# A new order for layer 0's first sweep over the adjacency in a four-layer graph network

**Trace summary.** The page is one execution under the profiler, slowest core; times in us unless marked ns, Lnnn a source line. Parts: engine busy times, 40 slices in busy tenths (PEclk is TensorE's granted clock), DMA queues, the critical chain, the costliest instruction groups (busy, mean ns, idle before and its releaser), DMA issues.

```text
span 1259.8 us, 8811 instructions
## 1 busy us (share of the span) xinstructions
PE 1190.9 (95%) x3100; PEld 556.2 (44%) x3100; DVE 750.7 (60%) x822; ACT 617.5 (49%) x437; POOL 145.1 (12%) x92
## 2 busy tenths in 40 slices
PE   2789999999799999999999999999999999999998
PEld 1434444444344444444445444444444444444444
DVE  7789766112685765666647567777467666741123
ACT  2113000000788887797765778887527485810000
POOL 2464222010330000000001000000110000000000
PEclk9899999999799999999999999999999999999999
DMA  9999887887289779486699545554765755648871
GB/s 364 422 366 366 335 319 276 293 305 268 95 304 398 301 296 346 159 316 253 275 390 367 209 158 180 187 193 174 277 228 229 300 209 225 218 171 303 305 272 33
DMA packets 51226, 336.51 MB, mean 267 GB/s; under 512 B 5610, under 2 KB 10480, under 8 KB 10608
## 3 DMA queue, kind: packets, MB, share of 16 engines
q1 hardware_dynamic: 41616, 303.06, 64.0%
q10 hardware_dynamic: 9568, 32.91, 6.5%
HBM read 303.44 MB, written 32.51 MB: 267 GB/s over the span
## 4 chain that ended last, share of the span: by engine, by line
PE 83%; DVE 6%; issue 4%; POOL 3%; ACT 2%; DMA 2%; SPq 0%; DVEq 0%; ACTq 0%; POOLq 0%
PE main L1080 52%; PE chain L1080 27%; PE small L1087 2%; DMA tiles<-in_adj_dram 2%; DVE weights L1018 1%; DVE recips L1020 1%; POOL d L683 1%; PE small L1110 1%; DVE weights L1025 1%; POOL ln_rstd L673 1%; DVE recips L896 1%; POOL operand_b L689 1%; ACT recips L795 1%; PE small L1094 1%; ACT recips L796 1%
## 5 line engine op out<-in xcount | busy, mean ns | idle before, releaser
L1080 PE MATMUL main<-tiles,operand_b 128*128 128x512 f32 x792 | 348.2, 594 | 1.1 <-POOL operand_b L689 1.1
L1080 PE MATMUL chain<-tiles,operand_b 128*128 128x512 f32 x688 | 315.7, 605 | 16.6 <-POOL operand_b L689 16.6
L1080 PE MATMUL main<-tiles,operand_a 128*128 128x512 f32 x512 | 227.6, 597 | 3.5 <-issue 3.5
L1080 PEld LDWEIGHTS main<-tiles,operand_b 128*128 128x128 f32 x792 | 148.8, 191 | 178.9 <-issue 178.9
L1080 PEld LDWEIGHTS chain<-tiles,operand_b 128*128 128x128 f32 x688 | 132.5, 194 | 183.3 <-issue 183.3
L1018 DVE TENSOR_TENSOR weights<-tiles,recips 128x2048 f32<-128x2048 f32 x64 | 147.0, 2297 | 89.9 <-ACT recips L796 73.1
L1025 DVE SCALAR_TENSOR_TENSOR weights<-tiles,recips 128x2048 f32<-128x2048 f32 x64 | 148.0, 2313 | 72.5 <-ACT recips L805 72.5
L804 ACT ACTIVATE recips<-recips,radial 128x2048 f32<-128x2048 f32 x64 | 127.9, 1999 | 80.3 <-DVE recips L1020 75.7
L1080 PEld LDWEIGHTS main<-tiles,operand_a 128*128 128x128 f32 x512 | 97.1, 192 | 121.5 <-issue 121.5
L1020 DVE SCALAR_TENSOR_TENSOR recips<-weights,recips 128x2048 f32<-128x2048 f32 x64 | 146.7, 2292 | 2.2
L795 ACT ACTIVATE recips<-tiles,tiny 128x2048 f32<-128x2048 f32 x64 | 127.6, 1993 | 34.3 <-DVE weights L1025 33.4
(11 more groups left out here) (102 smaller groups left out, 583.0 us busy)
## 6 DMA issues: line engine op xcount, KB each, us to landing
tiles<-in_adj_dram SPq DMA_DIRECT2D x249, 1024.0 KB, 5.6
kept_weights<-weights ACTq DMA_DIRECT2D x29, 1024.0 KB, 7.6
weights<-kept_weights SPq DMA_DIRECT2D x29, 1024.0 KB, 4.8
weights<-in_adj_dram SPq DMA_DIRECT2D x9, 1024.0 KB, 6.5
out_dram<-scratch ACTq DMA_DIRECT2D x8, 256.0 KB, 2.3
x<-in_x_dram SPq DMA_DIRECT2D x1, 1536.0 KB, 24.1
x<-in_x_dram SPq DMA_DIRECT2D x1, 512.0 KB, 5.1
w_sb<-in_L_gnn_W_dram ACTq DMA_DIRECT2D x3, 64.0 KB
```

The source lines that it names most:

```text
L1080: last = nc.tensor.matmul(bank[:, :], operand_of[s.layer][:, B * s.j + b, :], moving[:, b, :], start=s.first and b == 0, stop=s.last and b ...
```

**Old kernel.**

| | before |
|---|---|
| median of 3 executions | 1258.23 us (1257.52 to 1261.98) |
| the profiled execution's own time | 1261.74 us |
| its span in the trace | 1259.8 us |
| TensorE busy | 1190.9 us (95%) |
| VectorE, ScalarE, GpSimd busy | 750.7, 617.5, 145.1 us |
| mean granted TensorE clock | 0.986 |
| moved by DMA | 336.51 MB, mean 267 GB/s |
| input panels 2 to 7 | bias matrix multiplication of 0.38 us each; panels 0 and 1 (and 3) 0.60 us |
| last tile of row 0 landed, first product began | 27.53 us, 39.73 us |

**Reference program.**

```python
def layer0(x, adj, W, b, gamma, beta):
    rowsum = adj.sum(axis=1)
    d_inv_sqrt = rsqrt(rowsum + 1e-06)
    adj_norm = adj * d_inv_sqrt[:, None] * d_inv_sqrt[None, :]
    out = adj_norm @ (x @ W + b)
    out = (out - out.mean(axis=0)) * rsqrt(out.var(axis=0) + 1e-05) * gamma + beta
    return relu(out)

def layer1(x, adj, W, b):
    x1 = swish(adj @ x @ W + b)
    return swish(adj @ x1 @ W + b)

# x is 4096 x 128, adj is 4096 x 4096, all float32; h = relu(layernorm(x)) before each layer
x = x + layer0(h, adj, ...)
x = x + layer1(h, adj, ...)
x = x + layer2(h, adj, ...)   # S @ (h @ W + b), S a function of adj, entry by entry
x = x + layer3(h, adj, ...)   # d3 * ((adj + I) @ (d3 * h)) @ W + b, d3 from the row sums + 1
```

**Patch.** The first sweep gets a planner of its own. x is loaded in four pieces instead of two. One input panel is made per row of tiles, at fixed places in the row. The products of row i's tiles begin with the one that needs the oldest panel, and the rest are spread over the tiles of the row; the product of the last tile (7, 7) comes after the fifth tile of the second sweep's first row. When seven of the eight tiles of a row are summed, the sum is halved (2048 to 1024 columns), and the eighth tile is added in two halves; for rows 0, 1 and 2 it is also loaded in two pieces. The fold writes to a bank of its own; ScalarE reads the row sums, scales the support panel block by block (128 columns) and makes the diagonals; GpSimd keeps only the power -1/2. The first product of a panel waits block by block. Layer 0's bias is added by GpSimd, not by a matrix multiplication. The layer norm's small buffers have 8 slots instead of 2.

```diff
+ROW_SUMS_BANK = ("main", 1)
...
-SUPPORTS_AT = (0, 0, 11, 12, 25, 34, 39, 46)
-BIAS_PARTS = 3
+LAST_ROW_AFTER = (L0, 0, 4)
+HALVED_VISITS = (NP - 1, 2 * NP - 1, 3 * NP - 1)
+X_PAIR_BEHIND_VISIT = {NP - 1: 1, 2 * NP - 1: 2, 4 * NP - 1: 3}
+FIRST_ROW = ("norm 0 norm 1", "scale 0 transpose 0", "scale 1 support 0", "transpose 1 support 1", "", "", "", "")
+INPUT_ORDERS = {0: ("norm",), 4: ("scale", "transpose"), 5: ("support",)}
+LN_SLOTS = 8
...
-    rows = [(i, j, False, j <= i or early_layer0(i, j)) for i in up for j in fresh_last(i, range(NP - 1, i, -1)) + [i]]
+    rows = [(i, j, False, j <= i or early_layer0(i, j)) for i in up
+            for j in ([0] if i == 1 else []) + fresh_last(i, range(NP - 1, i, -1))[:7 if i != 1 else 6] + [i]]
...
+    def first_sweep(self, rows):
+        inputs = [Step("panel", layer=IN, i=i, stages=list(STAGES[IN])) for i in range(NP)]
+        visit_of = {}
+        def run(orders):
+            words = orders.split()
+            while words:
+                what, i = words.pop(0), int(words.pop(0))
+                if what == "product":
+                    j = int(words.pop(0))
+                    self.product(visit_of[i, j], L0, i, j, "chain")
+                elif what == "degree_row":
+                    self.made["degree_row", i] = self.small("degree_row", i=i).e
+                else:
+                    assert inputs[i].stages[0][1] == what, (what, i)
+                    self.stage(inputs[i])
+        for i in range(NP):
+            if i == 0:
+                orders = FIRST_ROW
+            else:
+                todo = [f"product {i} 0", f"product {i - 1} {i - 1}"][::1 if i > 1 else -1]
+                todo += [f"product {i - 2} {i - 1}"] if i >= 2 and early_layer0(i - 2, i - 1) else []
+                todo += [f"product {i} {j}" for j in range(1, i)]
+                todo.insert(3, f"degree_row {i - 1}")
+                orders, given = [], 0
+                for n in range(NP):
+                    upto = -(-(n + 1) * len(todo) // NP) if n < NP - 1 else len(todo)
+                    upto = upto if n >= NP - 2 else min(upto, len(todo) - 1)
+                    inputs_now = [f"{what} {i + 1}" for what in INPUT_ORDERS.get(n, ()) if i + 1 < NP]
+                    orders.append(" ".join(todo[given:upto] + inputs_now))
+                    given = upto
+            for n, (_, j, _, _) in enumerate(rows[NP * i:NP * i + NP]):
+                v = len(self.visits)
+                self.visits.append(Step("visit", i=i, j=j))
+                visit_of[i, j] = v
+                s = self.emit("row_add", visit=v, i=i, n=n, last=n == NP - 1)
+                s.before = self.row_visit if n else None
+                self.row_visit = v
+                self.row_adds += n > 0
+                s.adds = self.row_adds
+                if n == NP - 1:
+                    self.emit("fold", i=i)
+                    self.emit("degrees", i=i, support=self.made["support", i],
+                              diag_free=self.made.get(("degree_row", i - 2), -1) + 1)
+                    self.made_by[L0, i] = ("scaled", i)
+                run(orders[n])
+        self.last_row = visit_of[NP - 1, NP - 1]
...
-            sp.dma_start(x[:, 0:2 * B, :], x_in[:, 0:2 * B, :]).then_inc(x_loaded[0], 16)
+            def load_x(pair):
+                pair_blocks = slice(2 * B * pair, 2 * B * pair + 2 * B)
+                sp.dma_start(x[:, pair_blocks, :], x_in[:, pair_blocks, :]).then_inc(x_loaded[pair], 16)
+            load_x(0)
             for s in steps:
                 if s.kind == "load":
                     v = visits[s.visit]
-                    if s.visit == X_REST_AT:
-                        sp.dma_start(x[:, 2 * B:NBLK, :], x_in[:, 2 * B:NBLK, :]).then_inc(x_loaded[1], 16)
                     if v.before is not None:
 
                         old = visits[v.before]
@@ -646,7 +687,14 @@
                             sp.wait_ge(rows_added, old.added)
                         if old.radial:
                             sp.wait_ge(weights_masked, old.radial)
-                    sp.dma_start(tile_of(s.visit), adj_in[v.i, v.j, :, :, :]).then_inc(tile_loaded[v.slot], 16)
+                    if s.visit in HALVED_VISITS:
+                        halves = [(slice(0, 2), tile_loaded[v.slot]), (slice(2, 4), second_half_loaded[s.visit])]
+                    else:
+                        halves = [(slice(0, 4), tile_loaded[v.slot])]
+                    for part, loaded in halves:
+                        sp.dma_start(tile_of(s.visit)[:, part, :], adj_in[v.i, v.j, :, part, :]).then_inc(loaded, 16)
+                    if s.visit in X_PAIR_BEHIND_VISIT:
+                        load_x(X_PAIR_BEHIND_VISIT[s.visit])
...
+                if s.kind == "support" and s.layer == IN:
+                    wait_taken(pool, s.e)
+                    support = support0[:, B * s.i:B * s.i + B, :]
+                    nc.gpsimd.tensor_tensor(support, support, bias_rows[:, 2, :].unsqueeze(1).broadcast_to([P, B, P]), ALU.add)\
+                        .then_inc(support0_biased, 1)
+                elif s.kind == "norm":
...
-                elif s.kind == "fold":
+                elif s.kind == "degrees":
                     blocks = slice(B * s.i, B * s.i + B)
 
-                    wait_taken(pool, s.e)
+                    pool.wait_ge(sums_read, s.i + 1)
                     nc.gpsimd.tensor_tensor(d0[:, blocks], deg_in[:, blocks], minus_half[:, 0:B], ALU.pow)\
                         .then_inc(degree_ready, 1)
-                    pool.wait_ge(degree_ready, s.i + 1)
-
-                    wait_taken(pool, s.support)
-                    d = d0[:, blocks].unsqueeze(2).broadcast_to([P, B, P])
-                    nc.gpsimd.tensor_tensor(operand_of[L0][:, blocks, :], support0[:, blocks, :], d, ALU.mult)\
-                        .then_inc(operand0_ready, 1)
-                    if s.i:
-
-                        pool.wait_ge(small_done, s.diag_free)
-                    nc.gpsimd.tensor_tensor(diag[:, :, :], ident[:, :].unsqueeze(1).broadcast_to([P, B, P]), d,
-                                            ALU.mult).then_inc(diag_ready, 1)
...
+                elif s.kind == "degrees":
+                    act.wait_ge(folds_done, s.i + 1)
+                    nc.scalar.activation(deg_in[:, blocks], row_sums[:, blocks], ACT.Copy, bias=DEG_EPS)
+                    nc.scalar.activation(row_sum[:, blocks], row_sums[:, blocks], ACT.Copy).then_inc(sums_read, 1)
+                    act.wait_ge(support0_biased, s.i + 1)
+                    act.wait_ge(degree_ready, s.i + 1)
+                    for n in range(B * s.i, B * s.i + B):
+                        nc.scalar.activation(operand_of[L0][:, n, :], support0[:, n, :], ACT.Copy, scale=d0[:, n:n + 1])\
+                            .then_inc(operand0_ready, 1)
+                    if s.diag_free:
+                        act.wait_ge(small_done, s.diag_free)
+                    for b in range(B):
+                        last = nc.scalar.activation(diag[:, s.i % 2, b, :], ident[:, :], ACT.Copy,
+                                                    scale=d0[:, B * s.i + b:B * s.i + b + 1])
+                    last.then_inc(diag_ready, 1)
...
                         if s.i >= 2:
-                            dve.wait_ge(small_done, s.acc_free)
-                        before = tile_of(s.visit - 1)
-                        nc.vector.tensor_tensor(acc, before, tile, ALU.add).then_inc(rows_added, 2)
-                    elif s.n:
-                        dve.wait_ge(rows_added, s.visit)
+                            dve.wait_ge(folds_done, s.i - 1)
+                        nc.vector.tensor_tensor(acc, tile_of(s.before), tile, ALU.add).then_inc(rows_added, 1)
+                    elif s.n and not s.last:
+                        dve.wait_ge(rows_added, s.adds - 1)
                         nc.vector.tensor_tensor(acc, acc, tile, ALU.add).then_inc(rows_added, 1)
-                    if s.last:
-
-                        dve.wait_ge(rows_added, s.visit + 1)
-                        then(nc.vector.tensor_tensor(acc[:, 0:2, :], acc[:, 0:2, :], acc[:, 2:4, :], ALU.add))
+                    elif s.last:
+                        first, second = tile[:, 0:2, :], tile[:, 2:4, :]
+                        half = acc[:, 0:2, :]
+                        then(nc.vector.tensor_tensor(half, half, first, ALU.add))
+                        if s.visit in HALVED_VISITS:
+                            dve.wait_ge(second_half_loaded[s.visit], 16)
+                        nc.vector.tensor_tensor(half, half, second, ALU.add).then_inc(rows_added, 1)
+                        dve.wait_ge(rows_added, s.adds)
                         nc.vector.tensor_tensor(acc[:, 0, :], acc[:, 0, :], acc[:, 1, :], ALU.add)\
                             .then_inc(blocks_added, 1)
-                elif s.kind == "fold":
-                    dve.wait_ge(small_done, s.e + 1)
-                    sums = small[s.bank][:, 0:B]
```

(75 more changed lines are left out.)

48 lines of the change are left out of this document (16 added, 32 removed).

**Predicted.** The prediction took TensorE as the bound, busy without a gap from 210 us on. Gains of 2 + 12 + 5 + 3 less 3 to 6 gave 16 to 19 us; it took 16, so 1242 us, range 1235 to 1250 us.

**Outcome.** Change in run time: -0.94%.

| | before | changed |
|---|---|---|
| median | 1258.09 us (1257.52 to 1261.98, 4 runs) | 1247.35 us (1245.62 to 1248.12, 4 runs) |
| the profiled execution's own time | 1261.74 us | 1247.29 us |
| span in the trace | 1259.8 us | 1245.2 us |
| layer 0's last product has ended, layer 3's bias begins (timeline) | 313.27 us | 298.19 us |
| TensorE busy | 1190.9 us | 1184.7 us |

The ratio of the times is 0.9906, with a 95% interval from 0.9884 to 0.9929: 11.8 us less, give or take 2.8. The profiled execution of before is among its longest, so the two traces differ by 14.6 us. What follows the first two sweeps took as long in both: from 313.27 us on the kernel before takes 946.5 us more, the changed one 947.0 from 298.19 us (944.3 to 947.0 over all eight traces of this document).

The account below looks back on a forecast made before the run.

Parts of the forecast that it names:

- now a product on an old panel follows each fold and covers power and scaling: Later rows of the first sweep: a product of 3.5 us behind each fold covers power and scaling, about 4 us.
- the 12 us of waits: Later rows: six times TensorE waits for the new panel straight after a fold, about 12 us in all, to be gained.
- a gain of 2 us at the start: Row 0: the multiplication of 2.35 us becomes a first short one on ScalarE, some 0.4 us; gain 2 us.
- New stalls and gaps: Transposes stalled behind ScalarE's copies in rows 2 and 3, gaps in rows 1 to 3 while tiles arrive: cost 3 to 6 us.
- The lowered clock: After long panel waits two products take 8.80 us instead of 7.03; some 5 us to gain for three of them.
- Taking the bias off TensorE: Eight bias multiplications leave TensorE: about 3 us gained.
- The rival, that ScalarE's one queue makes panels late: TensorE waits 3 us more in each of eight rows; kernel ends about 1265 us; slower by over 0.5%: 0.03.

**Why the prediction was right, and where it was not.**

**The direction and the range were right.** It said 1242 us within 1235 to 1250; the measured 1247.35 us lies near the upper end. It forecast a gain of 16 us, and 10.7 us by the medians (11.8 us by the ratio of 0.9906, interval 0.9884 to 0.9929) came.

**The main cause of the outcome is the shorter chain from fold to panel; the new order is not needed for the gain.** A fold is TensorE's sum of a row of tiles over partitions; from it GpSimd and ScalarE make a panel, which the next products wait for. In the kernel before with nothing changed but that ScalarE scales the support panel block by block and makes the diagonals, the time was 1246.15 us, ratio 0.9902 (0.9881 to 0.9923): the whole gain. The wait for the panel behind row 5's fold went from 2.41 us to 0.47 us there, and the two products behind it from 8.80 us (the pace after three of the four such waits before) to 7.11 us. All waits for a panel fell from 17.7 to 6.8 us in that run.

**The step that failed: "now a product on an old panel follows each fold and covers power and scaling".** It laid the 12 us of waits to the old order, with the panel awaited straight after a fold, and counted ScalarE's shorter scaling as a gain of 2 us at the start. The order of TensorE's instructions had that cover already: a fold at 158.48 us, a product of 3.68 us at 159.29, and only then the wait of 2.41 us for the panel at 165.37. The chain of 6.08 us was longer than the cover by just that. With ScalarE's first block in place of GpSimd's 2.35 us it is 4.15 us, and 0.47 us of wait are left. The prediction read the releaser of the wait and not what stood between fold and wait. When the cover was really taken out of the changed kernel, it took 1272.98 us, so cover matters; but the kernel before had it.

**The size of the panel waits was right.** 14 us (2 for the first panel, 12 for six others) were forecast, and waits for a panel fell by 14.3 us, from 17.7 to 3.4. That is luck in part: the waits were counted rightly, but they ended because the same change also shortened the chain, not for the reason given.

**Three terms were too kind.** New stalls and gaps were put at 3 to 6 us. Waits of a fold for the row's sums alone grew by 6.3 us, from 7.4 to 13.7: row 0's fold waits 10.0 us instead of 7.4, as TensorE's input work ends 1.6 us sooner and the fold starts 1.0 us later, and row 1's waits 3.7 us, which it did not before. TensorE's idle time fell by 8.4 us in all (68.9 to 60.5). The lowered clock was put at 5 us; the products on tiles of layer 0 took 2.0 us less (208.9 to 206.9), as slow products in the new early rows (two in 9.18 us at 38.25, one in 5.40 at 56.02, one in 5.02 at 94.19) made up for most of what the three slow pairs (8.80 us each) had cost. Taking the bias off TensorE was put at 3 us, and TensorE's records did lose 3.7 us; but with the bias back on TensorE the changed kernel takes 1246.15 us, no more than with it on GpSimd. GpSimd's addition delays VectorE's sums (row 0's fold at 33.00 us with it, at 31.99 without). In the two traces the terms come to 14.3 + 3.7 + 2.0 less 6.3, 13.7 us of the 14.6 us between them; the medians lie only 10.7 us apart, as the traced execution of before was a long one.

**The gains overlap.** With GpSimd's scaling put back in the changed kernel it takes 1251.99 us. So the rest of the change gives about 7 us with the long chain (ratio to before 0.9947, interval 0.9928 to 0.9965) and, beside ScalarE's scaling, none that can be measured; and ScalarE's scaling gives 13.4 us in the old order (medians 1259.55 and 1246.15 of one comparison), 4.6 us in the new. Both remove the same waits. Part of what the rest does is itself a shorter chain: behind row 5's fold GpSimd's power takes 1.57 us instead of 3.03, since it starts late in an addition of VectorE and no longer at the start of one, and the wait falls by the same 1.46 us; only in row 6 does a second covering product end a wait of 2.4 us. Spreading the pieces of x is worth 3.2 us in the changed kernel: with the last three of the four behind one tile the time is 1250.59 us.

**The rival, that ScalarE's one queue makes panels late, did not happen.** ScalarE began with the scaling about 0.1 us after GpSimd's power had ended (row 0: power to 37.61, scaling from 37.70), and from 110 us on TensorE has no gap in the sweep. The only wait for a panel that is left is the first, of 3.4 us.

What was not separated: the halved row sums, the last tiles in two loads, the eight layer norm slots and the new bank for the folds; no run undoes them alone. Nor was ScalarE's scaling tried in one piece, so what it owes to the engine and what to the four blocks is open (an estimate from the trace: the four blocks take 1.28 us in all, so a product that waited for all of them would start about 0.9 us later). It is not settled either what takes back the 3 us that the x pieces give in the changed kernel.

**What to carry to other kernels.**

Before crediting a new order with ending a wait, list what already stands between the producer's start and the wait: the wait is the chain less the cover, and here cutting the chain did as much as the reordering and the cut together. Two cures of one wait do not add, so test the cheaper one alone first; here one engine change of a dozen lines gave all that the whole rewrite gave. Moving a small operation to an idle engine can tie unrelated work together through that engine's queue (12.3 us lost in the old order), and on GpSimd it held up VectorE's additions besides (a fold 1.0 us later).

**What the runs showed that was not expected.**

- The same power on a 128x4 tile by GpSimd takes 1.0 us or up to 3.0 us, depending on where it falls in VectorE's additions of two tiles. With VectorE idle it took 1.02 us (changed kernel):

```profile
204.94 1.02 POOL L737 TENSOR_TENSOR d<-deg_in,minus_half 128x4 f32<-128x4 f32 x1 [27.38 <-ACT row_sum L795]
```

Started 0.13 us into an addition it took 3.03 us, till 0.87 us after the addition's end (kernel before):

```profile
189.77 2.29 DVE L893 TENSOR_TENSOR recips<-tiles 128x2048 f32<-128x2048 f32 x1
...
189.90 3.03 POOL L683 TENSOR_TENSOR d<-deg_in,minus_half 128x4 f32<-128x4 f32 x1 [21.62 <-DVE deg_in L907]
```

Started 0.02 us ahead of one it took 1.01 us (the changed kernel with no product between a fold and its panel):

```profile
141.89 1.01 POOL L737 TENSOR_TENSOR d<-deg_in,minus_half 128x4 f32<-128x4 f32 x1 [2.60 <-ACT row_sum L795]
...
141.91 2.32 DVE L936 TENSOR_TENSOR recips<-recips,tiles 128x2048 f32<-128x2048 f32 x1 [0.48 <-DMA tiles<-in_adj_dram]
```

- Adding one GpSimd operation per panel cost the old order 12.3 us (1246.15 to 1258.45), far more than its own 1.3 to 3.2 us each. Half of it is one layer norm whose power stood behind the addition in GpSimd's queue, though GpSimd had been idle for 9.75 us before the addition.
- Idle gaps of 2.0 to 4.1 us without cover cost more than their own length: 19.7 us of waits moved layer 0's end by 27.9 us, as the products behind them lost 13.2 us at a lowered clock, where the changed kernel loses 4.3 us in these rows (0.92 granted on average over the first 210 us, 0.97 with cover).
